# The bound of the exponent: squares of the two halves added on DVE, one product on TensorE instead of two

## The diff under test

For the second half of each chunk DVE adds the square of the first half to that of the second, in place, behind a drain. TensorE sums the result by one product, which starts and stops its accumulation itself. The counts of the semaphores stay as they were.

```diff
     def norm_tensor(t, slot):
-        for et in range(2):
-            ins = t.matmul(pF[1][0:1, :], s_oc_b[:], s_sq[:, slot * 1024 + et * 512: slot * 1024 + (et + 1) * 512],
-                           start=(et == 0), stop=(et == 1))
-        ins.then_inc(nm_t, 1)
+        t.matmul(pF[1][0:1, :], s_oc_b[:], s_sq[:, slot * 1024 + 512: slot * 1024 + 1024],
+                 start=True, stop=True).then_inc(nm_t, 1)
...
-        v.tensor_mul(s_sq[:, slot * 1024 + et * 512: slot * 1024 + (et + 1) * 512], dst, dst).then_inc(sq_v, 1)
+        ins = v.tensor_mul(s_sq[:, slot * 1024 + et * 512: slot * 1024 + (et + 1) * 512], dst, dst)
+        if et:
+
+            v.drain()
+            ins = v.tensor_add(s_sq[:, slot * 1024 + 512: slot * 1024 + 1024],
+                               s_sq[:, slot * 1024 + 512: slot * 1024 + 1024], s_sq[:, slot * 1024: slot * 1024 + 512])
+        ins.then_inc(sq_v, 1)
```

## What the kernel has to compute

```python
x = x + _layernorm(_L0_attn_ref(_layernorm(x), ...))    # 8 heads, q and k of 2 x 128
x = x + _layernorm(_L0_ffn_ref(_layernorm(x), ...))     # 16 experts, 256 tokens each

# in _L0_attn_ref
Q1, Q2 = (Q[..., :dh], Q[..., dh:])
K1, K2 = (K[..., :dh], K[..., dh:])
scaling = 1.0 / math.sqrt(dh)
A1 = jnp.einsum('bhqd,bhkd->bhqk', Q1, K1) * scaling
A2 = jnp.einsum('bhqd,bhkd->bhqk', Q2, K2) * scaling
attn = jax.nn.softmax(A1, axis=-1) - lam * jax.nn.softmax(A2, axis=-1)
O = jnp.einsum('bhqk,bhkd->bhqd', attn, V)
```

## Where the time went without the edit

| | |
|---|---|
| time, median of 3 runs | 2438.77 us (lowest 2438.59) |
| the profiled execution | 2438.19 us, span of its slowest core 2436.3 us |
| busy in the span: TensorE, weight load, DVE, ScalarE | 84%, 60%, 39%, 34% |
| the chain that ended last | TensorE 60%, DMA 20%, DVE 6% |
| norm products (line 530) | 128, from 42.7 to 1034.5 us |
| 0 to 60 us | TensorE busy 32.09, DVE 31.41, ScalarE 31.44 us, DMA share 0.97 |
| 1250 to 2436 us | TensorE busy 862.80 of 1186 us, DMA share 0.97, granted clock 0.87 |

### Its profile

How to read it: one execution, slowest core, us unless ns; L and a number is a source line. 1 busy time by engine, 2 the same in 40 slices (tenths; PEclk the granted TensorE clock), 3 DMA queues, 4 the chain that set the end, 5 groups by cost and what they waited for, 6 DMA issues and landing times.

```text
span 2436.3 us, 41739 instructions; the slowest of 8 cores (2413.4 to 2436.3 us)
## 1 busy us (share of the span) xinstructions
PE 2043.9 (84%) x15449; PEld 1456.7 (60%) x15449; DVE 943.0 (39%) x2392; ACT 833.0 (34%) x1107; POOL 244.3 (10%) x300
## 2 busy tenths in 40 slices
PE   5899999999999999998885079967776786778777
PEld 3567777777777777777442066645554564555543
DVE  5344544545454454533454723212121221222116
ACT  5445555555645455566454010000000000000005
POOL 0000000000000000010001012011111111111103
PEclk9899999999999999999997589989898998889988
DMA  9795767759595868689688969999999999999898
GB/s 247 158 113 96 105 105 112 106 96 113 96 116 100 104 99 113 90 146 113 168 221 165 153 136 233 239 226 229 236 223 224 239 225 229 231 222 201 231 264 321
DMA packets 65350, 416.79 MB, mean 171 GB/s; under 512 B 10146, under 2 KB 10692, under 8 KB 37188
## 3 DMA queue, kind: packets, MB, share of 16 engines
q0 software_dynamic: 30528, 242.51, 64.4%
q1 hardware_dynamic: 33264, 170.93, 21.3%
q10 hardware_dynamic: 1364, 0.70, 0.1%
HBM read 587.39 MB, written 152.04 MB: 304 GB/s over the span
## 4 chain that ended last, share of the span: by engine, by line
PE 60%; DMA 20%; DVE 6%; another core or an unknown queue 5%; issue 3%; ACT 3%; DVEq 1%; ACTq 1%; SPq 0%; POOL 0%; POOLq 0%
PE pA L711 20%; DMA s_w1c<-w 9%; PE pS L631 9%; PE pF L665 8%; PE pY L1322 5%; PE pG L1307 5%; DMA s_w2c<-w 5%; PE pF L678 4%; PE pV L1307 4%; DMA s_w2c<-sc_w 4%; PE pH L510 1%; PE pF L530 1%; DVE s_oh L1247 1%; DVEq L380 1%
## 5 line engine op out<-in xcount | busy, mean ns | idle before, releaser
L817 ACT ACTIVATE s_et<-pS,s_bias 128x1024 bf16<-128x1024 f32 x512 | 570.3, 1114 | 467.7 <-PE pS L631 464.3
L711 PE MATMUL pA<-s_v,s_et 128*128 128x257 bf16 x4096 | 547.7, 274 | 19.8 <-DVE s_oc L736 8.0
L711 PEld LDWEIGHTS pA<-s_v,s_et 128*128 128x128 bf16 x4096 | 389.1, 98 | 135.9 <-issue 63.4
L1307 PE MATMUL pG<-s_xgT,s_w1c 128*128 128x256 bf16 x2048 | 265.1, 294 | 154.5 <-DMA s_w1c<-w 134.2
L1359 ACT ACTIVATE s_gs<-pG 128x512 bf16<-128x512 f32 x128 | 76.3, 597 | 862.0 <-PE pG L1307 862.0
L1307 PEld LDWEIGHTS pG<-s_xgT,s_w1c 128*128 128x128 bf16 x2048 | 213.9, 105 | 198.7 <-issue 160.0
L631 PE MATMUL pS<-s_qt,s_kt 128*128 128x256 bf16 x2048 | 307.6, 273 | 2.3 <-ACT s_et L817 2.0
L1391 DVE TENSOR_TENSOR s_hb<-pV,s_gs 128x512 bf16<-128x512 f32 x128 | 88.4, 691 | 464.6 <-PE pV L1307 463.8
L1322 PE MATMUL pY<-s_w3c,s_hb 128*128 128x512 bf16 x1024 | 248.7, 399 | 18.2 <-DMA s_w3c<-w 18.1
L1307 PE MATMUL pV<-s_xgT,s_w2c 128*128 128x256 bf16 x2048 | 234.0, 273 | 11.5 <-DMA s_w2c<-w 11.4
L1307 PEld LDWEIGHTS pV<-s_xgT,s_w2c 128*128 128x128 bf16 x2048 | 199.7, 98 | 50.2 <-issue 15.6
(11 more groups left out here) (235 smaller groups left out, 1648.0 us busy)
## 6 DMA issues: line engine op xcount, KB each, us to landing
sc_w<-w POOLq DMA_DIRECT2D x102, 1024.0 KB, 12.7
s_w1c<-sc_w SPq DMA_DIRECT2D x34, 1024.0 KB, 17.4
s_w2c<-sc_w SPq DMA_DIRECT2D x34, 1024.0 KB, 25.1
s_w3c<-sc_w SPq DMA_DIRECT2D x34, 1024.0 KB, 33.6
s_w1c<-w POOLq DMA_DIRECT2D x30, 1024.0 KB, 44.8
s_w2c<-w POOLq DMA_DIRECT2D x30, 1024.0 KB, 53.2
s_w3c<-w POOLq DMA_DIRECT2D x30, 1024.0 KB, 61.9
s_xstage<-x SPq DMA_DIRECT2D x16, 512.0 KB, 8.8
```

Source lines behind the costliest of these rows:

```text
L711: ins = t.matmul(pA[qt][:, 0:257], s_et[q % 4][:, i * 256 + qt * 128: i * 256 + qt * 128 + 128], s_v[h % 2][:, kt * 257:(kt + 1) * 257], s ...
L817: s.activation(s_et[q % 4][:], pS[q % 2][:], AF.Exp, bias=s_bias[:, h % 2:h % 2 + 1], scale=SCALING).then_inc(exp_s, 1)
L1307: ins = t.matmul(banks[f // 2][:, (f % 2) * 256:(f % 2 + 1) * 256], wc[c % RING][:, f * 1024 + j * 128: f * 1024 + j * 128 + 128], xgT[:, ...
```

## On the chip

Run time stayed within half a per cent, down by 0.29%.

| | before | after |
|---|---|---|
| median | 2438.77 us | 2432.69 us |
| ratio | | 0.9971, 95% interval 0.9961 to 0.9982 |

The ratio makes the change worth 0.0029 x 2438.8 = 7 us, between 4.4 and 9.5 us: faster, and clear of the noise, but far within 2%. The medians are of 11 runs of each kernel; the ratio leaves out those in which some cores had a lower granted clock (two before, four after), and as the profiled execution of the changed kernel is one of these (cores 0, 1, 6 and 7 had 0.85 to 0.86 from 100 to 590 us), what follows is from its core 5, which had 1.00 there, set beside core 5 of the kernel before.

A forecast was written before the change was run, and what follows sets the result against it. TensorE was taken to bound attention, busy 168.17 of 170 us. 56 products at 0.21 us give 12 us, less 1 us for opening and transfers: 2438.8 - 11 = 2428 us, range 2418 to 2440.

The forecast's parts named there:

- One product per chunk is worth 0.21 us in attention: In attention, dropping the second norm product at 56 of 64 places gives back 0.21 us each, 12 us.
- It does not reach TensorE: In attention, squares are ready at least five steps before their product, so the 0.43 us addition on DVE costs TensorE nothing.
- DVE's free half: In a 170 us attention window DVE has 86 us free; the additions take about 4 us of it.
- The opening and the later stages take no more than 1 us: Outside attention: nothing counted for the first head's eight places, later stages start earlier, 1 us off for opening and transfers.
- The strongest way to a slower kernel: Expert stage ends with its transfers, returning 12 us; DVE chain adds 4 us in the opening: 2443 us; no separate chance.

## Looking back

### Why the prediction was right, and what its sum had left out

The forecast was 2428 us, no change beyond 2%; the measured median is 2432.69 us. The range, 2418 to 2440 us, held; but it would have held no change at all (2438.8 us) as well, so that it held says little for the steps behind it. Point by point:

**One product per chunk is worth 0.21 us in attention: right.** The prediction took the second of two products to cost 0.21 us, at 56 places in attention: 12 us. With the pair of norm products the attention product started 1.06 us after the scores, with the single one 0.84 us after them. With the addition left out altogether, or with the addition kept but DVE's order changed, a head of attention took 133.7 us instead of 135.4, which is eight times 0.21.

**"It does not reach TensorE": the step that failed.** The prediction asked when TensorE would want the sum of squares, found at least five steps of slack, concluded that the addition on DVE would not reach TensorE, and put its cost at nothing. That is true of the sum itself. But DVE takes its work in order, and the addition stands ahead of other work as well: at two steps in each of seven heads the next thing in its queue is the scaling of the attention output, which TensorE transposes two steps later and which had only 0.18 us to spare. The addition with its drain put it back by 0.51 us, so TensorE came to the transposes 0.33 us late, 14 times: 4.6 us, and the 12 us became 7. This is the main cause of the size of the result, and it is shown: with the scaling moved ahead of the addition the waits are gone, a head takes 133.7 us instead of 134.4, attention as a whole takes 1054.5 us instead of 1060.5 (1066.2 before the change), and the kernel stands at 0.9948 (0.9933 to 0.9963) of the kernel before instead of 0.9971 (0.9961 to 0.9982); the same move without the addition is worth nothing that can be told from zero (0.9991, 0.9981 to 1.0001); and the addition alone, with both products kept, brings the same 14 waits and makes a head 136.1 us. The Trainium skill, Perfetto Trace Analysis, section "Tensor Engine Instruction (MATMUL, LD_WEIGHTS)", says that DVE is a strict FIFO; the trace agrees, the scaling starting 0.34 us after the square without the addition and 0.85 us after it with it.

**DVE's free half: a true number that answered the wrong question.** The prediction held the addition to be cheap because DVE had 86 us of 170 free; after the change it still has about 81. Of these, 70 us are waits for results of TensorE; what was short was the time behind one instruction.

**The opening and the later stages take no more than 1 us: borne out as far as the runs go.** The strongest way to a slower kernel was that the expert stage ends with its transfers, giving the gain back, and that the opening grows by 4 us. With the addition made and both products kept, attention started when it did before (93.7 us in the mean of the cores, 94.0 before), and the time from the end of attention to the end of the core stayed the same (1253 to 1274 us before, 1252 to 1271 us with the scaling moved ahead of the addition).

So the forecast 11 us were 7 us. The sum took 1 us off for the opening and the transfers and nothing for what stands behind the addition in DVE's queue, where 4.6 us went. The trace of the kernel before had the sign of it: at the step concerned the scaling ended at 265.31 us and the transposes started at 265.63 us, 0.32 us later, less than the 0.43 us that the addition was taken to last.

### What to carry to other kernels

Work moved to an engine with time to spare is not free because its own result is wanted late. List what stands behind it in that engine's queue, and for each such item how long its reader lets it wait; here the smallest of these slacks, 0.18 us, and not the engine's busy share, set the price. Where an item with little slack is ready early, try putting it ahead: here the move of two lines took the gain from 7 to 12.7 us, and by itself, without the addition, it changed nothing that can be told from zero.

### What was not expected of the hardware

A wait costs TensorE more than its line in the waits says. The 14 waits for the scaled output add up to 2.6 us there (0.17 us each, one of 0.37 us), but each put the transposes back by 0.33 us against their scores (the long one by 0.53 us), 4.8 us in all, and the time of a head agrees with the larger number (134.39 us with the waits, 133.71 without: 0.68 us for two). Where nothing is waited for, the transposes start 0.44 us behind the scores although the scores are drawn as 0.60 us long: 0.16 us of overlap are lost ahead of the 0.17 us that count as idle. For the same reason the busy time says little: in the window from 590 to 760 us TensorE is drawn on core 5 as busy for 168.98 us before and for 168.48 us after, though two of the waits lie there. The Trainium skill, Perfetto Trace Analysis, section "Tensor Engine Instruction (MATMUL, LD_WEIGHTS)", says that the end of a TensorE instruction is an estimate of the profiler and not a measurement, which fits these numbers: on this engine starts are to be compared, not ends.
